# Fewer weight blocks copied ahead, a second norm split over two engines, and half-width tiles run in pairs on TensorE

## What was changed

- Only the first 6 of the 8 gate and up blocks of experts 1 to 7 are copied to bf16 (84 blocks, 7 a head over heads 0 to 11, with no remainder). Blocks 6 and 7 are read as f32 in the expert stage.
- The scale and shift of the second norm's transposed halves: half 0 stays on VectorE, half 1 goes to ScalarE.
- The shared expert's gate and up products alternate between two pairs of PSUM banks.
- In the down projection of an expert's 64-slot tile, two blocks of 512 columns are computed together: one goes to output partitions 0 to 63 (array columns 0 to 63), the other to 64 to 127, one PSUM bank and one copy-out for both, and two DMAs of 64 rows by 512.

```diff
@@ -250,7 +250,7 @@
     d_x1 = nc.dram_tensor("x1d", [LC, 128, D], F32)
     d_tab = nc.dram_tensor("tab", [NE * 1024, 16], I32)
     d_y = nc.dram_tensor("yd", [NE * 1024, D], F32)
-    d_wb = nc.dram_tensor("wbf", [NE - 1, 2 * HC, 128, DC * 128], BF16)
+    d_wb = nc.dram_tensor("wbf", [NE - 1, 12, 128, DC * 128], BF16)
     d_out = nc.dram_tensor("out", [LC, 128, D], F32, kind="ExternalOutput")
 
     es = ExitStack()
@@ -834,6 +834,7 @@
     n2_free = [None, None]
     n2_t = {}
     h2_ev = {}
+    h2_es = {}
     trf_tok = [None]
 
     def c_ab(l):
@@ -856,11 +857,15 @@
                     [n2_t[l], sc_free[half]] if k == 0 else (), inc=(k == 7))
             for k in range(8):
                 dc = half * 8 + k
-                sc_free[half] = h2_ev[l] = P.op(V, lambda v, dc=dc, k=k, half=half: v.tensor_scalar(
-                    h2[:, h0 + dc * 128:h0 + (dc + 1) * 128],
-                    sc_bf[:, half * 1024 + k * 128:half * 1024 + (k + 1) * 128],
-                    modc[:, 48 + dc:49 + dc], modc[:, 32 + dc:33 + dc], ALU.mult, ALU.add),
-                    [tp, mod_done[15], mod_done[19], pe_att, act_att] if k == 0 else ())
+                dst = h2[:, h0 + dc * 128:h0 + (dc + 1) * 128]
+                src = sc_bf[:, half * 1024 + k * 128:half * 1024 + (k + 1) * 128]
+                w = [tp, mod_done[15], mod_done[19], pe_att, act_att] if k == 0 else ()
+                if half == 0:
+                    sc_free[0] = h2_ev[l] = P.op(V, lambda v, dc=dc, dst=dst, src=src: v.tensor_scalar(
+                        dst, src, modc[:, 48 + dc:49 + dc], modc[:, 32 + dc:33 + dc], ALU.mult, ALU.add), w)
+                else:
+                    sc_free[1] = h2_es[l] = P.op(S, lambda s, dc=dc, dst=dst, src=src: s.activation(
+                        dst, src, AF.Identity, scale=modc[:, 48 + dc:49 + dc], bias=modc[:, 32 + dc:33 + dc]), w)
         n2_free[l % 2] = tp
 
     def c_d(l):
@@ -868,11 +873,13 @@
             trf_tok[0] = P.op(T, lambda t, dc=dc: t.matmul(
                 trf[:, l * 9:l * 9 + 9], h2[:, l * 2048 + dc * 128:l * 2048 + (dc + 1) * 128],
                 gsew[:, dc * 9:dc * 9 + 9], start=(dc == 0), stop=(dc == DC - 1)),
-                [h2_ev[l], tr_free[0]] if dc == 0 else (), inc=(dc == DC - 1))
-
-
-
-    casts = [(e, hc, w) for e in range(1, NE) for hc in range(HC) for w in range(2)]
+                [h2_ev[l], h2_es[l], tr_free[0]] if dc == 0 else (), inc=(dc == DC - 1))
+
+
+
+
+    NCAST = 6
+    casts = [(e, hc, w) for e in range(1, NE) for hc in range(NCAST) for w in range(2)]
     s_cast = [DSem(P, f"s_cast{e}") for e in range(1, NE)]
     cast_t = {}
 
@@ -930,11 +937,11 @@
                 if h == NH - 1 and it[1:] == (3, 3):
                     fill.add(slot15b())
             fill.pull(total * w / GAPS)
-            if h < 14 and it[0] == "T" and it[1:] != (0, 0):
+            if h < 12 and it[0] == "T" and it[1:] != (0, 0):
                 cast_some(1 if it[1] < 3 or it[2] % 2 == 0 else 0)
         if h < NH - 1:
             fill.drain()
-        if h == 13:
+        if h == 11:
             cast_some(len(casts))
     pe_att = (P.sem[T], P.cnt[T])
     act_att = (P.sem[S], P.cnt[S])
@@ -960,7 +967,7 @@
             usrc += [d_shg[i, :, :], d_shu[i, :, :]]
         else:
             for hc in range(HC):
-                if i == 0:
+                if i == 0 or hc >= NCAST:
                     usrc += [d_wg[i, hc, :, :], d_wu[i, hc, :, :]]
                 else:
                     uwait[len(usrc) - 4] = uwait[len(usrc) - 3] = [cast_t[i]]
@@ -970,23 +977,31 @@
     ring2.want(usrc[0:4])
 
     gu_free = [sc_free[2], sc_free[3]]
+    dn = [pj[:, 0:512], pj[:, 512:1024], pz[:, :]]
+    dn_free = []
+    sh_n = [0]
+    sh_act = [None]
 
     def sh_half(c, half, bufs):
+
+        first = sh_n[0] % 2 == 0
+        sh_n[0] += 1
+        ps = [sc[:, 1024:1536], sc[:, 1536:2048]] if first else dn[0:2]
+        fr = gu_free if first else dn_free
         for w in range(2):
             buf, ld = bufs[w]
             for dc in range(DC):
                 tm = P.op(T, lambda t, dc=dc, buf=buf, w=w: t.matmul(
-                    sc[:, 1024 + w * 512:1536 + w * 512], buf[:, dc * 128:(dc + 1) * 128],
+                    ps[w], buf[:, dc * 128:(dc + 1) * 128],
                     bass.AP(h2, half * 4 * 2048 + dc * 128, [[LC * 2048, 128], [2048, 4], [1, 128]]),
                     start=(dc == 0), stop=(dc == DC - 1)),
-                    [ld, gu_free[w]] + [h2_ev[half * 4 + k] for k in range(4)] if dc == 0 else (),
+                    [ld, fr[w]] + [x[half * 4 + k] for k in range(4) for x in (h2_ev, h2_es)] if dc == 0 else (),
                     inc=(dc == DC - 1))
             dst = acts[:, c * 1024 + half * 512:c * 1024 + (half + 1) * 512]
             if w == 0:
-                gu_free[0] = t_si = P.op(S, lambda s, dst=dst: s.activation(dst, sc[:, 1024:1536], AF.Silu),
-                                         [tm] + acts_free)
+                fr[0] = t_si = P.op(S, lambda s, dst=dst, ps=ps: s.activation(dst, ps[0], AF.Silu), [tm] + acts_free)
             else:
-                gu_free[1] = P.op(V, lambda v, dst=dst: v.tensor_mul(dst, dst, sc[:, 1536:2048]), [tm, t_si])
+                fr[1] = sh_act[0] = P.op(V, lambda v, dst=dst, ps=ps: v.tensor_mul(dst, dst, ps[1]), [tm, t_si])
         return tm
 
     def sh_all(c):
@@ -1009,6 +1024,7 @@
         ring2.free.append([o_last[(0, min(3, (i - 4) // 4))]])
     ring2.want(usrc[4:], uwait)
     acts_free = [o_last[(0, 3)]]
+    dn_free.extend([pj_free[0], pj_free[1], pz_free[0]])
     b01 = [ring2.get() for _ in range(4)]
     sh_half(0, 1, b01[0:2])
     c_c(1)
@@ -1143,8 +1159,6 @@
     s_y = [DSem(P, f"s_y{i}") for i in range(3)]
     yp_free = [o_last[(0, 3)]] * 3
     y_rot = [0]
-    dn = [pj[:, 0:512], pj[:, 512:1024], pz[:, :]]
-    dn_free = [pj_free[0], pj_free[1], pz_free[0]]
     dn_wait = [pz_free[1]]
     dn_rot = [0]
     y_all = {}
@@ -1172,22 +1186,42 @@
         t_act = gu_free[1]
         db = [ring2.get() for _ in range(HC)]
         for t, (t0, m) in enumerate(TILES):
+            r0 = e * CAP + t0
             for hf in range(2):
                 i = y_rot[0] % 3
                 y_rot[0] += 1
-                for q in range(2):
-                    dch = hf * 2 + q
+                if m == 64:
+
                     r = dn_rot[0] % 3
                     dn_rot[0] += 1
                     for hc in range(HC):
-                        tm = P.op(T, lambda tt, hc=hc, r=r, dch=dch, t0=t0, m=m: tt.matmul(
-                            dn[r][0:m, :], ac[:, hc * CAP + t0:hc * CAP + t0 + m],
-                            db[hc][0][:, dch * 512:(dch + 1) * 512], start=(hc == 0), stop=(hc == HC - 1)),
-                            [db[hc][1]] + ([dn_free[r], t_act] + dn_wait if hc == 0 else []), inc=(hc == HC - 1))
-                    dn_free[r] = a = P.op(S, lambda s, i=i, q=q, r=r, m=m: s.activation(
-                        yp[i][0:m, q * 512:(q + 1) * 512], dn[r][0:m, :], AF.Copy), [tm, yp_free[i]])
-                r0 = e * CAP + t0
-                yp_free[i] = P.dma(Y, d_y[r0:r0 + m, hf * 1024:(hf + 1) * 1024], yp[i][0:m, :], s_y[i], [a])
+                        for q in range(2):
+                            dch = hf * 2 + q
+                            tm = P.op(T, lambda tt, hc=hc, r=r, dch=dch, q=q, t0=t0: tt.matmul(
+                                dn[r][64 * q:64 * q + 64, :], ac[:, hc * CAP + t0:hc * CAP + t0 + 64],
+                                db[hc][0][:, dch * 512:(dch + 1) * 512], start=(hc == 0), stop=(hc == HC - 1),
+                                tile_position=(0, 64 * q)),
+                                [db[hc][1]] + ([dn_free[r], t_act] + dn_wait if hc == 0 else []),
+                                inc=(hc == HC - 1 and q == 1))
+                    dn_free[r] = a = P.op(S, lambda s, i=i, r=r: s.activation(
+                        yp[i][:, 0:512], dn[r], AF.Copy), [tm, yp_free[i]])
+                    for q in range(2):
+                        dch = hf * 2 + q
+                        yp_free[i] = P.dma(Y, d_y[r0:r0 + 64, dch * 512:(dch + 1) * 512],
+                                           yp[i][64 * q:64 * q + 64, 0:512], s_y[i], [a])
+                else:
+                    for q in range(2):
+                        dch = hf * 2 + q
+                        r = dn_rot[0] % 3
+                        dn_rot[0] += 1
+                        for hc in range(HC):
+                            tm = P.op(T, lambda tt, hc=hc, r=r, dch=dch, t0=t0: tt.matmul(
+                                dn[r], ac[:, hc * CAP + t0:hc * CAP + t0 + 128],
+                                db[hc][0][:, dch * 512:(dch + 1) * 512], start=(hc == 0), stop=(hc == HC - 1)),
+                                [db[hc][1]] + ([dn_free[r], t_act] + dn_wait if hc == 0 else []), inc=(hc == HC - 1))
+                        dn_free[r] = a = P.op(S, lambda s, i=i, q=q, r=r: s.activation(
```

(4 more changed lines are left out.)

## The program it belongs to

```python
mod = (_silu(c) @ wmod).reshape(4, 6, 1, -1)          # sa, ca, ga, sb, cb, gb
h = _layernorm(x) * (1 + ca) + sa
x = x + ga * attention(h, W_Q, W_K, W_V, W_O)         # 16 heads of 128, causal
h = _layernorm(x) * (1 + cb) + sb
scores = h @ gate_w.T; ew, ei = top_k(scores, 2); ew = softmax(ew)
expert_out = (silu(h @ w_gate[e].T) * (h @ w_up[e].T)) @ w_down[e].T   # hidden 1024
shared = silu(h @ sh_gate.T) * (h @ sh_up.T) @ sh_down.T               # hidden 2048
x = x + gb * (sum of ew * expert_out + sigmoid(h @ se_gate_w.T) * shared)
```

## Baseline

| | before |
|---|---|
| time, median of 3 runs | 2188.47 us (2170.3 to 2200.26) |
| time of the profiled execution | 2178.58 us |
| its span on the slowest core | 2177.0 us |
| spans of the 8 cores | 2156.4 to 2177.0 us |
| PE busy | 1904.2 us (87%) |
| DVE busy | 773.2 us (36%) |
| ACT busy | 454.6 us (21%) |
| moved by DMA | 374.39 MB, mean 172 GB/s |
| HBM read, written | 539.61 MB, 101.32 MB |

### Its profile

The page is one execution under the profiler, slowest core; times in us unless marked ns, Lnnn a source line. Parts: engine busy times, 40 slices in busy tenths (PEclk is TensorE's granted clock), DMA queues, the critical chain, the costliest instruction groups (busy, mean ns, idle before and its releaser), DMA issues.

```text
span 2177.0 us, 30371 instructions; the slowest of 8 cores (2156.4 to 2177.0 us)
## 1 busy us (share of the span) xinstructions
PE 1904.2 (87%) x11971; PEld 1109.3 (51%) x11971; DVE 773.2 (36%) x1445; ACT 454.6 (21%) x692; POOL 330.1 (15%) x577
## 2 busy tenths in 40 slices
PE   2459899999999999993737888999999999999698
PEld 1225556666666666661413444556556556655243
DVE  3532344444444444442514662111111111110077
ACT  2331322222232222220201111010111111111011
POOL 1110110111111111111200013222212211211121
PEclk9678888999999999996859999999999999999899
DMA  9996489999999999999998466889889999989976
GB/s 215 229 207 99 68 108 142 118 135 128 141 130 130 137 132 133 135 131 131 131 156 190 154 162 113 152 196 201 244 205 232 243 228 232 220 246 184 227 262 250
DMA packets 84946, 374.39 MB, mean 172 GB/s; under 512 B 14144, under 2 KB 14784, under 8 KB 74816
## 3 DMA queue, kind: packets, MB, share of 16 engines
q0 software_dynamic: 67520, 296.03, 80.0%
q1 hardware_dynamic: 17280, 76.34, 10.3%
HBM read 539.61 MB, written 101.32 MB: 294 GB/s over the span
## 4 chain that ended last, share of the span: by engine, by line
PE 72%; DMA 12%; DVE 8%; issue 3%; another core or an unknown queue 2%; ACT 2%; POOL 0%; DVEq 0%; SPq 0%; ACTq 0%; POOLq 0%
PE sc L1159 12%; PE sc L978 10%; PE pj L598 10%; PE pj L564 9%; PE pj L580 5%; PE pj L1183 5%; DMA rA<-wmod 4%; PE pj L816 4%; PE pj L419 3%; PE sc L666 3%; PE pz L738 3%; DMA gy<-yd,slots 3%; PE pz L1183 2%; DMA xl<-ximg 2%
## 5 line engine op out<-in xcount | busy, mean ns | idle before, releaser
L1159 PE MATMUL sc<-xgT,rD 128*128 128x320 bf16 x2048 | 281.0, 300 | 1.3 <-DVE xgT L1131 1.3
L564 PE MATMUL pj<-hT,rA 128*128 128x512 bf16 x1024 | 247.7, 394 | 6.4 <-DVE hT L541 2.8
L598 PE MATMUL pj<-wv,hT 128*128 128x256 bf16 x2048 | 251.6, 278 | 0.0
L676 ACT ACTIVATE pb<-sc,negm 128x2048 bf16<-128x2048 f32 (+7 forms) x128 | 155.4, 1218 | 445.5 <-DVE negm L673 210.0
L1159 PEld LDWEIGHTS sc<-xgT,rD 128*128 128x128 bf16 x2048 | 200.9, 98 | 81.2 <-issue 1.4
L673 DVE TENSOR_REDUCE negm<-sc 128x1 f32<-128x2048 f32 (+7 forms) x128 | 169.2, 1353 | 195.2 <-PE sc L669 190.7
L978 PE MATMUL sc<-h,rD 128*128 128x512 bf16 x1024 | 227.1, 384 | 10.9 <-ACT acts L986 7.1
L598 PEld LDWEIGHTS pj<-wv,hT 128*128 128x128 bf16 x2048 | 200.4, 100 | 29.4 <-issue 1.2
L816 PE MATMUL pj<-wo,zp 128*128 128x512 bf16 x512 | 125.6, 402 | 56.2 <-DMA wo<-wo 45.4
L722 DVE COPY pt<-trf 128x1024 bf16<-128x1024 bf16 (+1 forms) x160 | 102.0, 637 | 192.3 <-PE trf L714 192.3
L978 PEld LDWEIGHTS sc<-h,rD 128*128 128x128 bf16 x1024 | 100.1, 99 | 132.5 <-issue 16.8
(11 more groups left out here) (134 smaller groups left out, 2032.8 us busy)
## 6 DMA issues: line engine op xcount, KB each, us to landing
rD<-wbf POOLq DMA_DIRECT2D x112, 512.0 KB, 13.8
rA<-wmod POOLq DMA_DIRECT2D x96, 512.0 KB, 24.8
rD<-wd POOLq DMA_DIRECT2D x64, 512.0 KB, 15.9
wbf<-wg POOLq DMA_DIRECT2D x56, 512.0 KB, 34.5
wbf<-wu POOLq DMA_DIRECT2D x56, 512.0 KB, 34.3
xl<-ximg SPq DMA_DIRECT2D x16, 1024.0 KB, 11.4
yd<-yp SPq DMA_DIRECT2D x32, 512.0 KB, 8.5
rA<-wk POOLq DMA_DIRECT2D x16, 512.0 KB, 19.5
```

What stands on the lines that cost most here:

```text
L564: tm = P.op(T, lambda t, dc=dc, b=b, q=q: t.matmul(pj[:, b * 512:(b + 1) * 512], buf[:, dc * 128:(dc + 1) * 128], hT[:, dc * 2048 + q * 51 ...
L598: tm = P.op(T, lambda t, dc=dc, b=b, k=k, c0=c0: t.matmul(pj[:, b * 512 + k * 256:b * 512 + (k + 1) * 256], hT[:, c0:c0 + 128], wvb[i][dc ...
L676: ex = P.op(S, lambda s: s.activation(pb[i][:, p0:p0 + n], sc[:, c0:c0 + n], AF.Exp, bias=negm[:, l:l + 1], accum_out=lsum[:, l:l + 1]), [ ...
L1159: tm = P.op(T, lambda t, dc=dc, buf=buf, w=w: t.matmul(sc[:, 1024 + w * 512:1024 + w * 512 + CAP], buf[:, dc * 128:(dc + 1) * 128], xT[:, ...
```

## A guess before measuring

The prediction took TensorE to bound the kernel almost everywhere, except at the end of attention. Gains of 60 (end of attention) + 12 (experts) + 5 (norm and banks) = 77 us gave 2112 us, range 2078 to 2146.

## Measured

The kernel now needs 4.6% less time.

| | before | after |
|---|---|---|
| time, median of 4 runs | 2183.57 us (2170.3 to 2200.26) | 2082.64 us (2080.38 to 2090.26) |
| ratio after to before | | 0.954, 95% interval 0.9467 to 0.9613 |
| time of the profiled execution | 2178.58 us | 2082.14 us |
| spans of the 8 cores | 2156.4 to 2177.0 us | 2048.8 to 2080.6 us |
| PE busy on the slowest core | 1904.2 us (87%) | 1851.9 us (89%) |

The kernel became 101 us faster; 77 us were forecast (to 2112 us, from the median of 2188.47 us of the three runs of before then known), and the measured time lies inside the forecast range, 4.6 us above its lower end.

What follows compares the result with a forecast made beforehand.

Steps and rivals of the forecast that it cites:

- 60 of the 79.1 us of waits, clock loss included: End of attention: of TensorE's waits for wo (45.4 us) and wmod (33.7 us), 60 us come back.
- Those loads share one queue with the copies, of which the last 14 are issued in one go just ahead of them: End of attention: wo and wmod loads queue with the weight copies; dropping 28 of 112 copies also drops the burst.
- DMA starts to bind, and I count 12 of the 30 us: Experts: paired matmuls save 30 us, but 11% more bytes read put DMA at about 1.05, leaving 12 us.
- The split of the second norm and the second pair of banks: I count 5: Second norm and shared products: at most the 7.1 us behind ACT and a little DVE time go; 5 us counted.
- The strongest way to the other side: DMA binds through all experts, giving back 40 us; wo loads recover only 30 us; about 2195 us, no separate chance given.

## Afterwards

### Why the prediction was right in its direction and range, and where it was short

**The main cause.** One DMA queue carries both the weight copies made ahead of time and the loads that TensorE needs now. With 112 copies TensorE waited 33.7 us for wmod (the weights of the products for `mod`) and 45.4 us for wo (those of the output projection) at the end of attention; with 84 it waited 4.8 and 7.4 us. Putting the 112 copies back, all else as changed, brought back 35.5 and 47.3 us, and block 5 of the output projection started 72 us later than in kernels of the same set with the 84 copies. By the stages 80 of the 101 us are this; nothing else of the change touches the work up to there.

**The sum.** The forecast was 60 us for the end of attention, 12 for the experts and 5 for the norm and the banks. By the stages it was 80, 2 and 23, and 6 us were lost in the tail. So the first and the last term were too small by 20 and 18 us, and the second and the tail took 16 back. That the time stayed inside the range is in part luck: without those 16 us it would have been some 2067 us, under the lower end of 2078.

**"60 of the 79.1 us of waits, clock loss included."** The right place and the right mechanism; mis-sized, it measured 80 in the mean of the cores. Two things were taken too low, the waits by some 7 us (79.1 us became 12.2) and the clock by its 12. The forecast held back 19 us because the wo blocks "still have to stream in", but streaming them into an empty queue cost 7.4 us of waits: TensorE uses them one after the other, not all at the start. And the clock came on top. From the start of head 13 to block 5 of the output projection, with the same matmuls, core 0 in windows (busy time of PE, PEld, DVE, ACT, POOL, then clock, DMA share, GB/s), before and after:

```profile
921.00:1169.00 248.00, 151.60 (x873) 81.49 (x885) 82.94 (x141) 39.49 (x65) 26.15 (x50) 0.75 0.98 145
```

```profile
924.00:1098.00 174.00, 139.91 (x870) 79.52 (x881) 82.76 (x141) 38.62 (x63) 15.82 (x30) 0.87 0.67 125
```

248 us became 174. 64 us of this are the two waits on that core (77.0 to 12.9 us). 11.7 us are TensorE's own busy time: a mean clock of 0.75 over 248 us means the lower level of 1.2 GHz for half of it, 123 us by the records, and 44 us after the change.

**"Those loads share one queue with the copies, of which the last 14 are issued in one go just ahead of them."** This says that the last 14 copies, issued at once behind head 13, hold up both loads. True for wo only; for wmod the order of time in the trace before speaks against it. On core 0 the long wait for wmod ended at 1001.71 us, as this row shows (start, length, in brackets the wait ahead of it):

```profile
1001.71 1.49 PE L419 MATMUL pj<-rA,silu_rep 128*128 128x512 bf16 x3 [25.25 <-DMA rA<-wmod]
```

while the burst is issued behind head 13, by the trace from 1006.9 to 1013.6 us (all copies of `wu`: durations of the issue, then first and last start):

```profile
L154 POOL DMA_DIRECT2D wbf<-wu x56: 488/496/988, 250.6 to 1013.6; - x56
```

With the 14 left out and 7 a head kept up to head 13, the wait for wo fell to 5.5 us while that for wmod stayed at 35.2 us. The wmod loads were held up by the steady copies: at 7 a head the lag of the queue grew from head to head (copies landed after 13.6 us early on and after 45.4 us late), and in head 11 a wk block took 32 us to land; with 84 copies at 6 a head the lag stayed near 20 to 25 us for copies, that wk block took 10 us, and the wmod wait was 11.5 us. The two halves are about equal: dropping the burst moves the start of block 5 by some 39 us, easing heads 12 and 13 by another 41. (Block 5 started at 1173 us before, at 1134 us on the higher-clocked cores without the burst, at 1093 us in the change. Within one set, in the mean of all cores, it was 1140.4 us without the burst and 1101.4 us with the copies as changed and other blocks as f32: 39 us.) The Trainium skill, page "DMA: Bandwidth & Descriptors", section "Two DMAs through the same engine are not ordered", says that within one queue of one DMA engine descriptors start in order. The traces fit that: the 16 wo blocks landed after a median of 76.7 us behind the burst, after 30.7 us with the burst alone left out, and after 33.4 us in the changed kernel.

**"DMA starts to bind, and I count 12 of the 30 us."** This set 30 us for the paired matmuls against 18 us for the f32 reads. Both costs were real and the balance too kind: it came to 2 us. Pairs alone (with all copies) shortened the stretch from expert 1 on from 542.8 to 518.0 us; the f32 blocks alone (without pairs) lengthened it to 566.5 us; both together left 543.7 us. Pairs -25, f32 +24, net +1 us there, and -3 us in expert 0, which never read copies. What did not hold is the picture of a single limit, the larger of TensorE's and DMA's time: by it the pairs would have been worth little beside a full queue. They were worth 18 to 23 us beside the f32 blocks, and the wait for wd, the down weights, was the same with and without them (24.1 and 24.9 us on one core), though the DMA share from 1500 to 1900 us was 0.98 with them and 0.91 without. The two costs nearly added. Half of the f32 cost on the slower cores hangs on the order: with as many f32 blocks at the front of the expert, ahead of the bf16 ones and not right ahead of wd, the stretch took 535.2 us. The ring of 17 buffers fits both findings: by the issue times in the traces the eight wd blocks of experts 1 to 7 are asked for 35 to 20 us before the first down projection matmul, and this lead is the same before, after, without pairs and with the f32 blocks first. The pairs shorten work behind that point and leave the lead as it is. That a longer lead would take the waits away was not tested.

**"The split of the second norm and the second pair of banks: I count 5."** Mis-sized by a factor of almost five: 23.4 us by the stages, and 24.0 us come back when both are undone. The forecast looked at the 7.1 us that the shared products waited behind ScalarE and called the rest a little VectorE time. The view that it used held the other part in a row of its own, a wait of the output projection for a PSUM bank that VectorE empties. On core 0 between 1180 and 1270 us, the kernel before:

```profile
PE pj L816 <- DVE tmp L825: 9.8, 5, 2.3
```

After the change 0.3 us are left; with the split undone it is 9.8 us again. The bank waits because VectorE works in program order and had the norm's 16 pieces ahead of it, 4.1 us in each period. How the other 12 us divide between the split and the banks was not separated.

**Not forecast:** the tail became 5.6 us longer (129.0 to 134.6 us). TensorE's wait for the shared down weights there is 18.7 us in place of 12.2 on the slowest cores. The f32 blocks are not the cause: with all 112 copies, and so none of them, the tail took 135.1 us. With the pairs undone it took 131.3 us. Why was not tested.

**"The strongest way to the other side."** This was that the f32 reads cost the experts 40 us and the wo loads win back only 30. Neither happened: the f32 reads cost 24 to 31 us, and the waits for wo and wmod went nearly whole.

### What to carry to other kernels

Work that is moved ahead "into the background" of a shared queue is not free when it ends in time on average: look at how long the ordinary loads of that queue take to land, whether that time grows from one stage to the next (13.6 to 45.4 us here, at 7 copies a head), and at what comes next that needs several of them at once. Leaving out a quarter of the copies paid 80 us where the queue was late and cost some 25 us where it was used, so the pace (6 a head in place of 7) and the remainder at the end matter as much as the number. Where TensorE seems busy but stands 2 us in each period, follow the bank that it waits for to the engine that empties it: giving half of the norm's pieces to another engine was worth 12 us here before the end of the output projection, and 23 us together with the second pair of banks.

### What was not expected of the hardware

- Two matmuls of 64 output rows in the two column halves of the array, issued in turn into one PSUM bank, ran at twice the rate within 2%: 16 in 1.92 us, 8 single ones in 1.89 us.
- While HBM-to-HBM converting copies ran, the DMA engines were at a share of 1.00 at only 134 GB/s; in the expert stage 229 GB/s passed at 0.90. So a full share alone does not tell how many bytes pass. The kernel before, core 0, windows as above:

```profile
600.00:700.00 100.00, 97.18 (x731) 65.45 (x740) 46.11 (x78) 31.40 (x52) 12.35 (x24) 1.00 1.00 134
```

- With f32 reads ahead of wd, the two cores of a pair can drift apart: in the changed kernel the stretch from expert 1 on took 550 to 554 us on four cores and 534 to 538 us on the others, one of each pair that shares a sequence. With 6 copies a head, on another chip, two pairs did so and two stayed level (547 and 550, 548 and 549 us). With all weights copied it was 517 to 521 us on all eight.
